# Order of the operand loads and of the first guard at the start of attention

### What does this kernel compute?

```python
def _L0_attn_ref(x, Wq, bq, Wk, bk, Wv, bv, Wo, bo):
    ...
    q = _rope(proj(Wq, bq), e)
    k = _rope(proj(Wk, bk), e)
    v = proj(Wv, bv)
    scale = jnp.sqrt(jnp.asarray(dh, x.dtype))
    att = jnp.einsum('bhqd,bhkd->bhqk', q, k) / scale
    causal = jnp.tril(jnp.ones((t, t), dtype=bool))
    att = jnp.where(causal[None, None], att, -jnp.inf)
    att = jax.nn.softmax(att, axis=-1)
    y = jnp.einsum('bhqk,bhkd->bhqd', att, v)
    y = y.transpose(0, 2, 1, 3).reshape(b, t, e)
    return jnp.einsum('bte,fe->btf', y, Wo) + bo
...
x = x + 0.5 * _L0_ffn_ref(_layernorm(x, axis=-1), ...)
x = x + _L0_attn_ref(_layernorm(x, axis=-1), ...)
x = x + 0.5 * _L0_ffn_ref(_layernorm(x, axis=-1), ...)
```

### What does the change do?

`load_operands` can load the query half or the key half of a chunk alone. In the loop over the chunks, the query loads of chunk c (for c = 0, 1) are issued after its own stores, and the key loads of chunk c after the query store of chunk c + 1. Behind the loop come both loads of the second group and then the loads of chunk 2; chunk 3 follows the guard of j = 1 (before: of j = 2). The guard of j = 0 is stored and loaded from ACT's queue, the others from SyncE's as before. PE waits for three of the four value copies before its first rowmax, and for the fourth before its first scores.

```diff
--- before.py
+++ after.py
@@ -412,15 +412,27 @@
 
         return TPC * j + kt - TPC * chunks[j][1] + 1
 
-    def load_operands(sp, g, cols, done):
+    def load_operands(sp, g, cols, done, which=(0, 1)):
 
 
         b, heads, rows = g % 2, slice(g * HPG, (g + 1) * HPG), 3 * HD
         for r in range(3):
-            for src, at, dst in ((qsplit, 0, qa), (ksplit, r * HD, ka)):
+            for src, at, dst in [((qsplit, 0, qa), (ksplit, r * HD, ka))[w] for w in which]:
                 sp.dma_start(dst[r * rows:(r + 1) * rows, b, :, cols],
                              src.rearrange("l (i h) t -> (l i) h t", h=H)[at:at + rows, heads, cols]
                              ).then_inc(done, 16)
+
+    def pass_guard(queue, j):
+
+
+        g, c = chunks[j]
+        queue.wait_ge(guard_split, j + 1)
+        if j >= MD:
+            queue.wait_ge(guard_ready[j % MD], 16 * (j // MD))
+        queue.dma_start(guard[j % MD].rearrange("l r t -> r l t"), m3[:, j % MD, :, :]).then_inc(guard_stored[j % MD], 16)
+        queue.wait_ge(guard_stored[j % MD], 16 * (j // MD + 1))
+        queue.dma_start(qa[GUARD:GUARD + 3, g % 2, :, c * CH:(c + 1) * CH],
+                        guard[j % MD].rearrange("l (h q) t -> l h (q t)", h=HPG)).then_inc(guard_ready[j % MD], 16)
 
     def guard_rows(b):
 
@@ -531,10 +543,10 @@
                 load_table(3)
                 sp.dma_start(wos[:, :], wo_w[one].rearrange("o p d -> (o p) d")).then_inc(wo_loaded, 16)
 
-                def load_first(c):
-                    for i in (2 * c, 2 * c + 1):
-                        sp.wait_ge(parts_stored[i % PB], stored(i))
-                    load_operands(sp, 0, slice(c * CH, (c + 1) * CH), chunk_loaded[c])
+                def load_half(c, which):
+                    i = 2 * c + which
+                    sp.wait_ge(parts_stored[i % PB], stored(i))
+                    load_operands(sp, 0, slice(c * CH, (c + 1) * CH), chunk_loaded[c], (which,))
 
                 def load_second(c):
                     load_operands(sp, 1, slice(c * CH, (c + 1) * CH), second_loaded[c])
@@ -543,13 +555,20 @@
                     cols = slice(c * CH, (c + 1) * CH)
                     sp.wait_ge(part2_ready, 2 * c + 1)
                     sp.dma_start(qsplit[:, :, cols].rearrange("l p t -> p l t"), parts(2 * c)).then_inc(parts_stored[2 * c % PB], 16)
+                    if 1 <= c < NC - 1:
+                        load_half(c - 1, 1)
                     sp.wait_ge(part2_ready, 2 * c + 2)
                     sp.dma_start(ksplit[0:3, :, cols].rearrange("l p t -> p l t"),
                                  parts(2 * c + 1)).then_inc(parts_stored[(2 * c + 1) % PB], 16)
                     sp.dma_start(ksplit[3:5, :, cols].rearrange("l p t -> p l t"),
                                  parts(2 * c + 1)[:, 0:2, :]).then_inc(parts_stored[(2 * c + 1) % PB], 16)
-                    if c:
-                        load_first(c - 1)
+                    if c < NC - 2:
+                        load_half(c, 0)
+                sp.wait_ge(guard_zeroed, 1)
+                load_second(0)
+                load_second(1)
+                load_half(NC - 2, 0)
+                load_half(NC - 2, 1)
 
                 bulk = [(rts[:, :], router), (wgu[:, :, 0:M], w_gate.rearrange("e d m -> d e m")),
                         (wgu[:, :, M:2 * M], w_up.rearrange("e d m -> d e m")),
@@ -557,23 +576,12 @@
                 for ev in events:
                     if ev[0] == "maxout":
                         j = ev[1]
-                        g, c = chunks[j]
-                        sp.wait_ge(guard_split, j + 1)
-                        if j >= MD:
-                            sp.wait_ge(guard_ready[j % MD], 16 * (j // MD))
-
-                        sp.dma_start(guard[j % MD].rearrange("l r t -> r l t"), m3[:, j % MD, :, :]).then_inc(guard_stored[j % MD], 16)
-                        sp.wait_ge(guard_stored[j % MD], 16 * (j // MD + 1))
-                        sp.dma_start(qa[GUARD:GUARD + 3, g % 2, :, c * CH:(c + 1) * CH],
-                                     guard[j % MD].rearrange("l (h q) t -> l h (q t)", h=HPG)).then_inc(guard_ready[j % MD], 16)
-
-
-                        if j == 0:
-                            sp.wait_ge(guard_zeroed, 1)
-                            load_second(0)
-                            load_second(1)
+                        if j:
+                            pass_guard(sp, j)
+                        if j == 1:
+                            load_half(NC - 1, 0)
+                            load_half(NC - 1, 1)
                         elif j == 2:
-                            load_first(NC - 1)
                             load_second(2)
                         elif j == 3:
                             load_second(3)
@@ -805,6 +813,7 @@
                                    ACT.Copy).then_inc(values_ready, 1)
                 second(2 * NC - 2)
                 second(2 * NC - 1)
+                pass_guard(act, 0)
 
                 for ev in events:
                     if ev[0] == "scores":
@@ -859,7 +868,7 @@
 
 
                 pe.wait_ge(terms_ready, 4 * NC)
-                pe.wait_ge(values_ready, NC)
+                pe.wait_ge(values_ready, NC - 1)
                 mi = 0
                 pe.wait_ge(wo_loaded, 16)
 
@@ -947,6 +956,8 @@
                         _, s, j, kt, h = ev
                         g, c = chunks[j]
                         b = g % 2
+                        if s == 0 and h == 0:
+                            pe.wait_ge(values_ready, NC)
                         if kt == 0 and h == 0:
                             pe.wait_ge(guard_ready[j % MD], 16 * (j // MD + 1))
                         q0 = max(0, kt - TPC * c) * 128
```

### What did one profiled run look like?

The page is one execution under the profiler, slowest core; times in us unless marked ns, Lnnn a source line. Parts: engine busy times, 40 slices in busy tenths (PEclk is TensorE's granted clock), DMA queues, the critical chain, the costliest instruction groups (busy, mean ns, idle before and its releaser), DMA issues. The chain is left out here.

```text
span 1809.8 us, 31841 instructions
## 1 busy us (share of the span) xinstructions
PE 1642.4 (91%) x11424; PEld 765.5 (42%) x11424; DVE 1387.6 (77%) x2912; ACT 1132.8 (63%) x2403; POOL 420.1 (23%) x484
## 2 busy tenths in 40 slices
PE   5999999999949957999999999879999999995895
PEld 2433333333249933333333333433333333332895
DVE  7899978999165558999798995389997989944554
ACT  5355776677846633655767668536557666785664
POOL 6113101101127625103101010141031110100673
PEclk9999999999969969999999999899999999997997
DMA  5310023200011125100202000151002020000113
GB/s 154 100 29 2 2 54 87 84 9 2 2 43 47 47 99 159 42 1 2 54 2 54 3 2 1 58 159 42 1 2 54 2 54 3 2 2 32 43 46 90
DMA packets 56573, 75.48 MB, mean 42 GB/s; under 512 B 10175, under 2 KB 47364, under 8 KB 55296
## 3 DMA queue, kind: packets, MB, share of 16 engines
q1 hardware_dynamic: 50272, 61.94, 13.0%
q0 software_dynamic: 4992, 9.40, 2.1%
q10 hardware_dynamic: 1152, 2.10, 0.3%
HBM read 52.86 MB, written 21.46 MB: 41 GB/s over the span
## 5 line engine op out<-in xcount | busy, mean ns | idle before, releaser
L818 ACT ACTIVATE probs<-ps 128x512 f32<-128x512 f32 (+3 forms) x1920 | 878.5, 544 | 456.6 <-PE ps L958 454.9
L660 DVE TENSOR_REDUCE mpart<-ps 128x1 f32<-128x512 f32 (+3 forms) x1680 | 1013.2, 665 | 111.6 <-PE ps L908 58.6
L905 PE MATMUL ps<-ka,qa 96*128 96x512 bf16 (+3 forms) x1920 | 642.0, 351 | 27.1 <-DMA ka<-ksplit 23.0
L958 PE MATMUL ps<-qa,ka 96*128 96x512 bf16 (+3 forms) x1920 | 599.7, 348 | 0.9 <-DMA qa<-guard 0.3
L971 PE MATMUL ps<-probs,vv 128*9 128x512 f32 (+3 forms) x3840 | 441.2, 531 | 14.1 <-ACT probs L818 7.7
L767 POOL TENSOR_SCALAR_AFFINE_SELECT probs<-probs 128x512 f32<-128x512 f32 x192 | 121.6, 634 | 1160.5 <-ACT probs L818 1160.3
L905 PEld LDWEIGHTS ps<-ka,qa 96*128 96x128 bf16 x1920 | 187.0, 98 | 453.3 <-DVE mpart L660 316.5
L958 PEld LDWEIGHTS ps<-qa,ka 96*128 96x128 bf16 x1920 | 180.7, 98 | 177.8 <-ACT probs L818 68.0
L1210 PE MATMUL ps<-hT,probs 128*112 128x128 f32 x1248 | 152.0, 276 | 0.9 <-ACT hT L1234 0.9
L908 PE MATMUL ps<-mask_rows,identb 128*128 128x128 bf16 x768 | 152.3, 223 | 0.0
L1210 PEld LDWEIGHTS ps<-hT,probs 128*112 128x112 f32 x1248 | 144.5, 180 | 1.5 <-issue 1.4
(11 more groups left out here) (186 smaller groups left out, 963.7 us busy)
## 6 DMA issues: line engine op xcount, KB each, us to landing
qa<-qsplit SPq DMA_DIRECT2D x72, 96.0 KB
ka<-ksplit SPq DMA_DIRECT2D x72, 96.0 KB
qa<-qsplit SPq DMA_DIRECT2D x18, 384.0 KB
ka<-ksplit SPq DMA_DIRECT2D x18, 384.0 KB
probs<-rope SPq DMA_DIRECT2D x12, 512.0 KB, 6.2
qsplit<-arena SPq DMA_DIRECT2D x6, 384.0 KB, 3.4
ksplit<-arena SPq DMA_DIRECT2D x6, 384.0 KB, 2.8
tokens<-arena SPq DMA_DIRECT2D x2, 1040.0 KB, 3.9
```

Of the source, the lines that this page charges most:

```text
L660: dve.tensor_reduce(mpart[:, j % MD, h0:h0 + some, qt, kc], ps[:, bank, 0:some * w].rearrange("p (h w) -> p h w", h=some), axis=AX.X, op=A ...
L818: act.activation(probs[:, s % 2, h, 0:n], ps[:, u % SB, 0:n], ACT.Exp, scale=SCALE).then_inc(probs_ready, 1)
L905: ins = pe.matmul(dst, qa[0:KROWS, b, h0 + k, tile * 128:(tile + 1) * 128], ka[0:KROWS, b, h0 + k, kc * CH:kc * CH + n], start=True, stop= ...
L958: pe.matmul(dst, ka[0:KROWS, b, h, kt * 128:(kt + 1) * 128], qa[0:KROWS, b, h, c * CH + q0:(c + 1) * CH], start=True, stop=True).then_inc( ...
```

### How fast was the old version?

| | before |
|---|---|
| median of three runs | 1809.3 us (1809.27 to 1811.67) |
| the profiled execution, its own time | 1811.6 us |
| span of the profile | 1809.8 us |
| mean granted TensorE clock | 0.96 of full speed |
| PE busy | 1642.4 us (91%) |
| DVE busy | 1387.6 us (77%) |
| ACT busy | 1132.8 us (63%) |
| POOL busy | 420.1 us (23%) |
| median from issue to landing, qsplit store / ksplit store | 3.4 us / 2.8 us |

### What did the forecast say?

It took PE's 8.01 us wait for chunk 0's operands in each layer, caused by SyncE's queue, as the limit. Gain 2.4 + 0.4 = 2.8 us, less 0.2, times 3 layers: 7.8 us, giving 1801.5 us, range 1797 to 1806.

### Did it help?

The kernel needs nearly the same time, 0.16% more.

The change made the kernel slower. The median went from 1809.28 us (42 runs, 1807.08 to 1812.90) to 1811.95 us (42 runs, 1806.55 to 1818.05), a ratio of 1.0016 with a 95% interval of 1.0010 to 1.0022: about +2.9 us by the ratio, +2.7 between the medians. The scatter also doubled, from 5.8 to 11.5 us.

What follows compares the result with a forecast made beforehand.

Steps and rivals of the forecast that it cites:

- so some delay is hidden; I take 0.2 us a layer: At the first guard's trip through DRAM beside the 18 loads: delay partly hidden, costing 0.2 us a layer.
- The head start: At each layer's attention start: PE starts about 4.5 us earlier on chunk 0's operands, gaining 2.8 us a layer.
- The first step: Chunk 0's first reduction: DVE's last remainder ends at 43.45 us, so it moves by only 2.4 us.
- The second: Chunk 0's reductions: PE has filled three banks by then, so they start without waits, another 0.4 us a layer.
- The strongest way to slower: Guard from ACT's queue held up by 18 loads, 4 us or more past PE's slack each layer: about 1813 us; chance 0.05.

### Why was the prediction wrong?

The prediction was 1801.5 us (1797 to 1806), faster, from 3 x (2.8 - 0.2) = 7.8 us: a gain of 2.8 us a layer by TensorE's earlier start, less 0.2 us a layer for the guard beside the loads. The kernel took 1811.95 us, slower than before by 0.16%.

**The main cause of the measured outcome.** The change places 18 loads, some 1.7 MB, between the last store of the split operands and the arrival of the first guard, a transfer of 12 KB that TensorE waits for. With the same kernel and only those 18 loads held until the guard had landed, the time was 1796.37 us, ratio 0.9926 to before; with them beside the guard it was 1.0016. They cost 0.0090, about 16.3 us in all or 5.4 us a layer, which is more than the reordering gains (13.4 us). The other way round, the kernel before with chunk 0's loads left late, and only the second group's loads put ahead of the guard and the guard sent from ScalarE's queue, took 1824.71 us, ratio 1.0077: the cost without the gain.

**The step that failed: "so some delay is hidden; I take 0.2 us a layer".** The prediction knew of the collision and mis-sized it: where its sum has 0.2 us a layer, the times with and without the loads beside the guard give 5.4. It read the 0.3 us that PE waited for guards before the change as room. That wait shows the reverse. It is all from layer 3 of the kernel before (SyncE's queue, then the matmuls):

```profile
1200.54 0.31 SPq L565 DMA_DIRECT2D guard<-arena  x1
1203.94 0.77 SPq L567 DMA_DIRECT2D qa<-guard  x1
```

```profile
1206.38 0.39 PE L958 MATMUL ps<-qa,ka 96*128 96x512 bf16 x1 [0.29 <-DMA qa<-guard]
```

The guard's store took 3.40 us to its load back, and PE already waited. So with a way back of 2.4 us (1203.94 to 1206.38) a store of some 3.1 us was all that PE could hide, 1.4 us more than the 1.72 us of the first layer. After the change the store took 4.25, 3.87 and 3.57 us, and the way back was slowed as well: from its issue to the first scores 3.1 us in the first layer (57.26 to 60.38), 4.8 us in the second (706.87 to 711.67) and 4.4 us in the third. The wait in PE was 1.83, 3.12 and 2.38 us. The work that PE has ahead of the scores hides a fixed time from the guard's store on, about 5.4 us before (55.82 to 61.20) and 5.5 us after (53.01 to 60.38 - 1.83 = 58.55); the earlier start moves both ends, so none of it serves as extra room.

**What the sum lacked: the clock.** In layers 2 and 3 of the changed kernel the wait was followed by 3.4 us at half clock, and there the stretch from first to second guard grew by 1.2 us more than the first exp came late (in layer 2, 22.76 - 18.32 = 4.44 us against 9.08 - 5.80 = 3.28 us). In the first layer no such stretch followed and both grew by 1.98 us. With 12 dummy matmuls put into the wait, no stretch at half clock followed it and the time was 1808.42 us, though the guard's store took no less (4.0 us on average, 3.9 without them): 3.5 us below the changed kernel by medians, 5.6 us by the ratios. The clock also goes with the scatter of the single runs of the changed kernel: the two at a mean granted clock of 0.957 took 1817 us on average, the two at 0.963 took 1807 us.

**The head start was real, and larger than forecast.** The prediction had 2.8 us a layer: 2.4 from the earlier reductions, which wait for DVE's last remainder, and 0.4 from three filled banks. The first step holds: the first reduction moved from 45.89 to 43.05 us in the first layer, and PE's wait for the keys fell from 8.01 to 2.68 us. The second was under-sized, again by the clock. The kernel with the loads held back has the same early start. There the time from the start of the layer to the first guard's store shortened by 4.6, 4.4 and 3.7 us in the three layers, 12.7 us in all beside the measured 13.4 us. Of that 9.0 us is the earlier first reduction (forecast 7.2) and 3.7 us is shorter reductions (forecast 1.2). In the first layer 2.7 us of that is the earlier start, and 2.0 us that the reductions of chunk 0 took 6.15 us (43.23 to 49.38) instead of 8.11 (45.89 to 54.00). The stretches of that kernel, and then of the kernel before, show why (the third number from the end is the granted clock, 1.00 being 2.4 GHz):

```profile
40.10:43.50 3.40, 2.83 (x14) 1.44 (x11) 3.26 (x3) 2.42 (x5) 3.22 (x3) 0.53 0.77 233
43.50:50.70 7.20, 5.30 (x30) 2.31 (x31) 6.64 (x15) 0.47 (x1) 5.43 (x3) 1.00 0.78 265
```

```profile
40.50:50.70 10.20, 5.95 (x29) 3.60 (x30) 6.20 (x8) 3.92 (x6) 8.39 (x5) 0.51 0.94 242
50.70:54.00 3.30, 2.44 (x16) 1.10 (x13) 3.27 (x6) 0.00 (x0) 0.00 (x0) 1.00 0.87 291
```

Both kernels come out of the wait for chunk 0's operands at 1.2 GHz, after 8.01 us before and after 3.00 us here, so the length of the wait is not what differs. What differs is what the stretch at half clock meets. The view by stretches, cut finer, has the clock back at 2.4 GHz at 50.4, 698.9 and 1193.9 us before, 2.2 to 4.5 us after the first reduction (45.89, 696.66, 1191.71), with the reductions waiting for TensorE's slow matmuls. With the early start and the loads held back it is back at 43.3, 688.4 and 1179.9 us, as the first reduction starts or just ahead of it (43.23, 688.85, 1180.12): the stretch passes while DVE is still at the remainders, and the reductions take 6.15 to 6.16 us in each layer.

The early start does not bring this in each execution. In the first layer of the changed kernel the clock was 0.50 from 39.6 to 49.8 us. Its banks were full before DVE came to them, and TensorE stood idle for 1.47 us at half clock:

```profile
43.78 0.50 PE L914 MATMUL ps<-ka,qa 96*128 96x384 bf16 x1 [1.47 <-DVE mpart L668]
```

The reductions took 8.14 us there (43.05 to 51.19) against 8.11 before, so the filled banks saved nothing, and the gain to the guard was the 2.8 us of the forecast by luck: 2.84 us from the earlier start, none from the banks. In its third layer, with the clock back at 1189.9 us and the first reduction at 1190.43, they took 6.15 us.

**The rival that the prediction named.** The strongest way to slower in the prediction, the guard held up by those loads, was the right mechanism, and the time it named for this, about 1813 us, is close to the measured one; it was given a chance of 0.05, and 0.11 for an end within 0.2%, where the median fell. Its condition, 4 us or more past PE's slack in each layer, was too high: waits of 1.83, 3.12 and 2.38 us were enough, since the clock added its part. The issuing queue is not to blame: with the loads held back the guard's store from ScalarE's queue took 1.45 us in the first layer, and from SyncE's queue ahead of the loads the kernel took 1798.21 us, which the runs do not tell apart from 1796.37. The Trainium skill, page "DMA: Bandwidth & Descriptors", section "Issuing engines are not separate DMA queues", says that DMAs started by the scalar, sync or gpsimd engine run on the same 16 DMA engines and interleave. The 4.25 us that the guard's store from ScalarE's queue took beside SyncE's loads, against 1.45 us without them, agree.

**What stays open.** The size of the head start in each layer is known from one execution's trace of each kernel. Why the clock was back 3.1 to 3.7 us after TensorE's start in some layers and 8.3 and 10.7 us after it in others, with the same early start, is not shown; the runs do not say how often each stretch at half clock occurs over many executions. The share of the 16.3 us that the clock takes behind the wait is not settled: the dummy matmuls gave back 3.5 us by medians and 5.6 us by ratios, the rows of one execution show 1.2 us in each of two layers. Nor does all of the 16.3 us lie between the two guards: in the traces of the changed kernel and of the one with the loads held back, about 10 us do, and 4.0 us lie ahead of the first guard, largely in reductions that ran at half clock. In the first layer the clocks of the two kernels part at 43.3 us, before the first of the 18 loads goes out at 48.84 us, so those loads are not the reason there; whether they are in other layers is not shown. Which of the 18 loads hurt most, those of the second group or those of chunk 2, was not tried.

### What carries over to other kernels?

Before moving bulk transfers earlier, find the small transfer that the critical engine waits for next, and keep the bulk out of its window: one wait on its semaphore ahead of 18 loads turned a kernel 0.16% slower than before into one 0.74% faster. A second issuing queue lets the small transfer be issued, but it doesn't let it pass; here a 12 KB store took 1.4 to 2.1 us on nearly idle DMA engines and 3.5 to 6.9 us beside the loads. A wait of 2 to 3 us on TensorE is to be priced with the clock that follows it. The half clock behind a wait costs where another engine waits for the matmuls: with TensorE started early enough that the clock was back when the first reduction began, chunk 0's reductions took 6.15 us and not 7.0 to 8.1.

### What did the runs show of the hardware that was not expected?

A 12 KB store from one queue slowed from 1.45 us to 4.25 us, and to 6.87 us with more of the loads issued ahead of it (14 of 18, against 11), while the loads of the other queue kept the 16 DMA engines busy (a share of 0.84 and 0.83 from store to load back). After waits of 1.83, 3.12 and 2.38 us in the same execution of the changed kernel, TensorE went on at full clock once and fell to half clock for 3.4 us twice; after a wait of 3.5 us in the second layer of the old kernel with only the second group's loads put ahead of the guard and the guard sent from ScalarE's queue, it ran for 6.8 us at a granted clock of 0.51. Dummy matmuls that do no work for the result made the changed kernel 0.31% faster by the ratios.
